# One-hot tables stored once in bfloat16 and loaded by the later edge passes of a graph network, with four-deep row buffers

## What was changed

- The first compgcn pass makes both one-hot matrices in bfloat16, stores them to two DRAM tables (2 KB per partition and step, each) and widens `hot` to float32 on ScalarE for its own use. All later passes load `hot` and widen it on ScalarE; the `gat` and `att` passes load `dhot` and use it in bfloat16.
- Every pass has four row buffers, indices brought by a DMA from SyncE, and steps unrolled by four.
- In the compgcn passes the product `comp` is kept in PSUM and read from there; the iota of the first pass stands in PSUM. In `att` the edge product with its bias and the exponentials stay in PSUM.
- The query table of `att` is split into three bfloat16 parts, 24 matmuls per step in place of 8 float32 ones.
- VectorE and others load both block numbers of a step together; in `gat` VectorE loads four at once (those of this step and of the earlier one).

```diff
+RING, TWO = 4, 2
...
+        m.edge_hots = dram("edge_hots", [P, STEPS, BATCH * P], BF16)
+        m.dst_hots = dram("dst_hots", [P, STEPS, BATCH * P], BF16)
...
-def pipeline(eng, *parts, per_turn=2):
+    def step(self):
+        return ds(self.total(1, 0), 1)
+
+
+def pipeline(eng, *parts, per_turn=RING):
...
+def blocks_of(nc, eng, m, n, before=0):
+
+    groups = ds(n.total(PAIR, -before), PAIR + before)
+    _, ids = nc.values_load_multi_w_load_instructions(m.block_tab[0:1, groups], engines=[eng.engine], min_val=0, max_val=NB - 1)
+    return ids
...
 class Gather:
 
 
     def __init__(self, nc, m, st, table, width):
         self.m, self.table = m, table
-        self.rows = st.pair_sb("rows", [P, BATCH, width])
-        self.index = st.pair_sb("index", [P, BATCH], I32)
-        self.index_set = st.pair("index_set")
-        self.gathered = st.pair("gathered")
+        self.rows = ring_sb(st, "rows", RING, [P, BATCH, width])
+        self.index = ring_sb(st, "index", RING, [P, BATCH], I32)
+        self.index_in = ring_sem(st, "index_in", RING)
+        self.gathered = ring_sem(st, "gathered", RING)
         self.passed = st.sem("passed")
 
-    def program(self, pool, rows_used, per=1):
-
-        def indices(n):
-            pool.wait_ge(rows_used[n.q], n.count(per, per))
-            pool.tensor_copy(self.index[n.q][:, :], self.m.src_i[:, n.items()]).then_inc(self.index_set[n.q], 1)
-
-        def gather(n, items):
-            for j in items:
+    def load_index(self, sp, used):
+
+        def part(n):
+            sp.wait_ge(used, n.total(1, 1))
+            sp.dma_start(self.index[n.q][:, :], self.m.src_i[:, n.items()]).then_inc(self.index_in[n.q], 16)
+        return part
+
+    def program(self, pool, used):
+
+        def gather(n):
+            pool.wait_ge(self.index_in[n.q], n.count(16, 16))
+            pool.wait_ge(used, n.total(1, 1))
+            pool.sem_inc(self.passed, 1)
+            for j in range(BATCH):
                 pool.indirect_dma_start(self.rows[n.q][:, j, :], None, self.table,
                                         bass.IndirectOffsetOnAxis(ap=self.index[n.q][:, j:j + 1], axis=0))\
                     .then_inc(self.gathered[n.q], 16)
 
-        def most(n):
-            pool.wait_ge(self.index_set[n.q], n.count(1, 1))
-            pool.sem_inc(self.passed, 1)
-            gather(n, range(BATCH - 2))
-
-        def rest(n):
-            gather(n, range(BATCH - 2, BATCH))
-
-
-        pipeline(pool, (1, most), (0, indices), (1, rest))
+        pipeline(pool, (0, gather))
 
     def wait(self, eng, n):
         eng.wait_ge(self.gathered[n.q], n.count(16 * BATCH, 16 * BATCH))
...
-
-    dve.wait_ge(summed[n.q], n.count(1, 1))
-    dve.tensor_tensor(hot[n.q][:, :, :], repeat(m.iota_row[:, :], BATCH), spread(m.dst_l[:, n.items()], P), ALU.is_equal)\
-        .then_inc(hot_made[n.q], 1)
-
...
-
-    q = n.q
...
-    act.activation(dhot[q][:, :], dst[q][:, :], ACT.Abs, bias=minus_row[:, 0:1]).then_inc(dst_far[q], 1)
-    act.wait_ge(dst_far[q], n.count(1, 2))
-    act.activation(dhot[q][:, :], dhot[q][:, :], ACT.Relu, scale=-1.0, bias=m.ones[:, 0:1]).then_inc(dst_hot[q], 1)
-
-
...
+
+
+    def __init__(self, m, st, ring):
+        self.m, self.ring = m, ring
+        self.half = ring_sb(st, "hot_half", TWO, [P, BATCH, P], BF16)
+        self.full = ring_sb(st, "hot", ring, [P, BATCH, P])
+        self.hot_in = ring_sem(st, "hot_in", TWO)
+        self.widened = st.sem("widened")
+
+    def start(self, act):
+        act.sem_inc(self.widened, TWO)
+
+    def load(self, sp):
+
+        def part(n):
+            q = n.of(TWO)
+            sp.wait_ge(self.widened, n.total(1, 1))
+            sp.dma_start(self.half[q][:, :, :].rearrange("p b e -> p (b e)").unsqueeze(1), self.m.edge_hots[:, n.step(), :])\
+              .then_inc(self.hot_in[q], 16)
+        return part
+
+    def widen(self, act, summed, per):
+
+        def part(n):
+            q = n.of(TWO)
+            act.wait_ge(self.hot_in[q], n.seen(TWO, 16, 16))
+            act.wait_ge(summed, n.total(per, per))
+            act.activation(self.full[n.of(self.ring)][:, :, :], self.half[q][:, :, :], ACT.Copy).then_inc(self.widened, 1)
+        return part
+
+    def wait(self, eng, n):
+        eng.wait_ge(self.widened, n.total(1, TWO + 1))
 
...
-def add_groups(dve, m, n, banks, width, added, acc, op=ALU.add):
-
-
-    for g in range(PAIR):
-        b = dve.value_load(m.block_tab[0:1, n.group(g)], min_val=0, max_val=NB - 1)
-        dve.wait_ge(added, n.total(PAIR, g + 1 + PAIR))
-        dst = acc[:, ds(b, 1), 0:width]
-        dve.tensor_tensor(dst, dst, place(banks, g, width).unsqueeze(1), op).then_inc(added, 1)
+def add_groups(nc, dve, m, n, banks, width, added):
+
+
+    for g, b in enumerate(blocks_of(nc, dve, m, n)):
+        dve.wait_ge(added, n.total(PAIR, g + 2 * PAIR))
+        dst = m.acc[:, ds(b, 1), 0:width]
+        dve.tensor_tensor(dst, dst, place(banks, g, width).unsqueeze(1), ALU.add).then_inc(added, 1)
 
 
 def wait_added(eng, n, added):
 
-    eng.wait_ge(added, n.total(PAIR, 1))
+    eng.wait_ge(added, n.total(PAIR, PAIR))
 
...
-        comp = st.pair_sb("comp_s", [P, BATCH, DIM])
-        hot = st.pair_sb("hot", [P, BATCH, P])
...
-        rel_ps, sum_ps = m.ps[0:2], m.ps[2:4]
+        rel_ps, sum_ps, iota = m.ps[0:2], m.ps[2:4], m.ps[6][:, 0:P]
+        comp = [m.ps[4 + q][:, :].rearrange("p (b d) -> p b d", b=BATCH) for q in range(TWO)]
...
+                def store_hots(n):
+                    q = n.of(TWO)
+                    sp.wait_ge(hot_made, n.total(1, 1))
+                    sp.dma_start(m.edge_hots[:, n.step(), :], half[n.q][:, :, :].rearrange("p b e -> p (b e)").unsqueeze(1))\
+                      .then_inc(hot_out[n.q], 16)
+                    sp.wait_ge(dst_hot, n.total(1, 1))
+                    sp.dma_start(m.dst_hots[:, n.step(), :], dhot[q][:, :].unsqueeze(1)).then_inc(dhot_out[q], 16)
...
+                def widen(n):
+                    act.wait_ge(hot_made, n.total(1, 1))
+                    act.wait_ge(summed, n.total(1, 1))
+                    act.activation(wide[n.of(TWO)][:, :, :], half[n.q][:, :, :], ACT.Copy).then_inc(hot_wide, 1)
...
+                def edge_hot(n):
+                    wait_past(dve, hot_out[n.q], n.count(16, 0))
+                    dve.wait_ge(hot_wide, n.total(1, 1))
+                    dve.tensor_tensor(half[n.q][:, :, :], repeat(iota, BATCH), spread(m.dst_l[:, n.items()], P), ALU.is_equal)\
+                        .then_inc(hot_made, 1)
...
-                    dve.tensor_tensor(comp[q][:, :, :], g.rows[q][:, :, :],
+                    dve.tensor_tensor(comp[q], g.rows[n.q][:, :, :],
                                       rel_ps[q][:, :].rearrange("p (b d) -> p b d", b=BATCH), ALU.mult)\
...
-                    pe.wait_ge(rel_hot[q], n.count(1, 2))
-                    pe.wait_ge(comp_made[q], n.count(1, 1))
+                    q = n.of(TWO)
+                    pe.wait_ge(rel_hot, n.total(1, TWO + 1))
+                    pe.wait_ge(comp_made, n.total(1, RING - 1))
...
-                pipeline(act, (1, pack), (1, bring), (2, fading), (2, power), (1, edge_to_dst), per_turn=RING)
+                hots.start(act)
+                pipeline(act, (1, pack), (1, bring), (0, hots.widen(act, summed, PAIR)), (2, fading), (2, power))
...
-                def edge_hot(n):
-                    dve.wait_ge(summed, n.total(PAIR, PAIR))
-                    dve.tensor_tensor(hot[n.q][:, :, :], repeat(iota, BATCH), spread(m.dst_l[:, n.items()], P), ALU.is_equal)\
-                        .then_inc(hot_made, 1)
+                earlier = []
...
                 def maxima(n):
                     q = n.of(TWO)
                     view = pick_ps[:, 0:BATCH * (HEADS + 1)].rearrange("p (b h) -> p b h", b=BATCH)
-                    ids = blocks_of(dve, n)
+                    first = n.turn is None and n.total(1, 0) == 0
+                    ids = blocks_of(nc, dve, m, n, 0 if first else PAIR)
+                    earlier[:], ids = ids[:-PAIR], ids[-PAIR:]
                     dve.wait_ge(picked, n.total(1, TWO + 1))
                     dve.tensor_scalar(pen[q][:, :].unsqueeze(2), view[:, :, HEADS:HEADS + 1], -1.0, -FAR, ALU.add, ALU.mult)\
                         .then_inc(penal, 1)
...
                 def add(g):
                     def part(n):
                         q = n.of(TWO)
-                        if g == 0:
-                            ids[:] = blocks_of(dve, n)
-                        b = ids[g]
+                        b = (earlier or blocks_of(nc, dve, m, n))[g]
+                        if g == PAIR - 1:
...
                 pipeline(dve, (2, maxima), (1, scan), (2, logits), (1, run_ends), (2, keep_fade), (3, add(0)), (2, messages),
-                         (3, add(1)), (0, edge_hot), per_turn=RING)
+                         (3, add(1)))
...
                 pe.sem_inc(picked, TWO)
                 pe.sem_inc(dst_rows, TWO)
```

(97 more changed lines are left out.)

391 lines of the change are left out of this document (200 added, 191 removed).

## The program it belongs to

```python
# 1: two relation-weighted layers (compgcn)
comp = x[src] * rel_emb[l][ridx]
agg_f = segment_sum(comp * norm * fmask, dst)      # and agg_b with bmask
x = relu(agg_f @ w_fwd[l] + agg_b @ w_bwd[l] + x @ w_loop[l])
# 2: messages from node and edge features (32 per edge), summed by dst
msg = relu(concat(x[src], edge_attr_32) @ msg_w1 + msg_b1)
# 3: three graph attention layers (8 heads; 256, 256 and 128 channels)
logits = leaky_relu(al_s[src] + al_d[dst])
e = exp(logits - segment_max(logits, dst)[dst])
out = segment_sum(e * xw[src], dst) / segment_sum(e, dst)
# 4: edge attention (8 heads), edge features of 64
score = exp(clip((K[src] * Q[dst] * E).sum(-1) / sqrt(8), -5, 5))
out = segment_sum(score * V[src], dst)
```

## The kernel as it stood

| | before |
|---|---|
| time, median of 3 (us) | 10514.3 (10507.4 to 10517.7) |
| the profiled execution: its time, its span (us) | 10513.7, 10511.4 |
| busy share: TensorE, its weight loads, VectorE, ScalarE, GpSimd | 68%, 59%, 50%, 18%, 63% |
| mean granted TensorE clock | 0.626 |
| GpSimd per step, busy + idle: first and second compgcn pass (us) | 11.3, 11.3 |
| the same: message pass, `att` pass (us) | 10.7, 10.7 |
| TensorE share busy, clock: 1000 to 2300 us (compgcn) | 61%, 0.59 |
| the same: 5500 to 6800 us (`gat`, 256 channels) | 79%, 0.67 |
| the same: 8600 to 9400 us (`gat`, 128 channels, and node work) | 76%, 0.51 |
| the same: 9400 to 10400 us (`att`) | 88%, 0.50 |
| TensorE matmuls of one `att` step: sums, query rows, edge products, transposes (us) | 3.5, 3.7, 2.0, 1.1 |

### Its profile

The page is one execution under the profiler, slowest core; times in us unless marked ns, Lnnn a source line. Parts: engine busy times, 40 slices in busy tenths (PEclk is TensorE's granted clock), DMA queues, the critical chain, the costliest instruction groups (busy, mean ns, idle before and its releaser), DMA issues. The chain is left out here.

```text
span 10511.4 us, 139346 instructions
## 1 busy us (share of the span) xinstructions
PE 7135.4 (68%) x31465; PEld 6194.0 (59%) x31466; DVE 5278.9 (50%) x13681; ACT 1896.1 (18%) x4610; POOL 6605.8 (63%) x6850
## 2 busy tenths in 40 slices
PE   0266666666665555547888877888877888688887
PEld 0256565555553444434666655666666777678887
DVE  1233332333332222234777765777756777544444
ACT  0000000000001111112222222222223333222222
POOL 0277775777773777713666634666627777367776
PEclk9855655555556777755666676666665555555555
DMA  0122221222221222203444423444424444244443
GB/s 9 43 58 59 57 59 40 62 59 57 58 54 38 60 60 60 60 21 97 142 141 141 141 85 119 141 141 141 141 64 111 113 111 113 56 116 120 120 120 102
DMA packets 685282, 917.39 MB, mean 87 GB/s; under 512 B 429785, under 2 KB 469403, under 8 KB 685094
## 3 DMA queue, kind: packets, MB, share of 16 engines
q0 software_dynamic: 233472, 500.97, 18.5%
q1 hardware_dynamic: 450726, 414.73, 13.2%
q10 hardware_dynamic: 1024, 1.05, 0.0%
HBM read 899.55 MB, written 17.37 MB: 87 GB/s over the span
## 5 line engine op out<-in xcount | busy, mean ns | idle before, releaser
L1502 POOL DMA_INDIRECT gat_rows<-xw_table,gat_index x2736 | 2590.4, 947 | 1933.8 <-issue 824.6
L1741 PE MATMUL bank<-gat_msg_s,gat_hot 128*128 128x264 f32 (+1 forms) x5472 | 1918.2, 522 | 106.7 <-DVE gat_msg_s L1651 106.6
L1741 PEld LDWEIGHTS bank<-gat_msg_s,gat_hot 128*128 128x128 f32 x5472 | 1394.9, 296 | 377.7 <-issue 110.7
L828 PE MATMUL bank<-gcn_rel,gcn_rhot 100*128 100x64 f32 x3648 | 836.3, 424 | 1019.7 <-DVE gcn_rhot L794 1019.7
L828 PEld LDWEIGHTS bank<-gcn_rel,gcn_rhot 100*128 100x128 f32 x3648 | 794.5, 330 | 1077.2 <-issue 588.3
L683 POOL DMA_INDIRECT gcn_rows<-x_table,gcn_index x912 | 1017.0, 1115 | 276.5 <-issue 257.0
L683 POOL DMA_INDIRECT gcn_rows<-in_x,gcn_index x912 | 1007.7, 1105 | 276.7 <-issue 257.4
L683 POOL DMA_INDIRECT msg_rows<-pre_table,msg_index x912 | 945.9, 1037 | 277.4 <-issue 258.2
L683 POOL DMA_INDIRECT att_rows<-pre_table,att_index x912 | 943.1, 1034 | 276.8 <-issue 254.2
L1719 PEld LDWEIGHTS bank<-gat_ends_s,gat_hot 128*128 128x128 f32 x5472 | 1004.3, 276 | 37.4 <-issue 4.2
L1719 PE MATMUL bank<-gat_ends_s,gat_hot 128*128 128x9 f32 x5472 | 950.1, 312 | 3.3 <-DVE gat_ends_s L1592 3.3
(11 more groups left out here) (293 smaller groups left out, 10442.0 us busy)
## 6 DMA issues: line engine op xcount, KB each, us to landing
gat_dst<-dst_rows SPq DMA_DIRECT2D x342, 512.0 KB
gcn_ids<-rel_rows SPq DMA_DIRECT2D x228, 400.0 KB
att_dst<-dst_rows SPq DMA_DIRECT2D x114, 512.0 KB, 4.0
gat_rows<-xw_table,gat_index POOLq DMA_INDIRECT x2736
att_attr<-in_edge_attr SPq DMA_DIRECT2D x228, 128.0 KB
gcn_rows<-in_x,gcn_index POOLq DMA_INDIRECT x912
gcn_rows<-x_table,gcn_index POOLq DMA_INDIRECT x912
msg_rows<-pre_table,msg_index POOLq DMA_INDIRECT x912
```

The source lines that it names most:

```text
L828: ins = pe.matmul(rel_ps[q][:, j * DIM:(j + 1) * DIM], rhot[q][:, j * P:(j + 1) * P], rel[:, :], start=True, stop=True)
L1502: pool.indirect_dma_start(rows[n.q][:, j, :], None, table, bass.IndirectOffsetOnAxis(ap=index[n.q][:, j:j + 1], axis=0))\
L1741: ins = pe.matmul(sum_ps[g][:, 0:wide], hot[n.q][:, g * GROUP + j, :], msg[q][:, g * GROUP + j, :], start=j == 0, stop=j == GROUP - 1)
```

## Measured

The edit saved 6.2% of the run time.

| | before | after |
|---|---|---|
| time, median (us) | 10516.0 (4 runs) | 9867.7 (9851.6 to 9869.6, 4 runs) |
| ratio after / before | | 0.9381, 95% interval 0.9365 to 0.9398 |
| span of the profiled execution (us) | 10511.4 | 9849.8 |
| busy share: TensorE, VectorE, ScalarE, GpSimd | 68%, 50%, 18%, 63% | 66%, 46%, 20%, 62% |
| mean granted TensorE clock | 0.626 | 0.668 |

The account below looks back on a forecast made before the run. GpSimd was taken to bound four of the seven edge passes, VectorE the gat passes. Gains of 180 + 80 + 55 + 170 less 10 made 475 us, so 10,040 us was predicted, range 9,830 to 10,220.

Parts of the forecast that it names:

- Four passes bound by GpSimd, gathers held up by the one-hot: Compgcn, message, last attention passes: GpSimd sets the pace, VectorE's all-SBUF one-hot write stretches gathers; steps fall to 10.0–10.5 us.
- The gather of 2.19 us: Kernel before: a gather overlapping VectorE's 1.22 us one-hot write, operands all in SBUF, took 2.19 us; undisturbed 0.94 us.
- The size of that gain: Over 114 steps each: 2 x 90 us in the compgcn passes, 80 in the message, 55 in the last attention pass.
- The index copies moved to a DMA: GpSimd-bound passes: the change moves the index copies to a DMA; no separate size was given.
- The gat passes: VectorE sets 11.8 us period; one-hot and exposed load go, 1.8 us stay exposed; 0.5 us a step, 170 us gained.
- The query table split into bfloat16 parts: Query table of the last attention pass: splitting it costs some 10 us.
- The way to a slower kernel: Gat passes wait on the widened table or half-clock TensorE: 13.3 us a step, 10,550 us; chance of slower 0.04.
- The bytes: Table loads in later passes: the two carry the bytes of the load they replace; no time was charged.

## Review

### Why the prediction was right, and where its terms were off

The forecast was 10,040 us, and 9,868 were measured: inside the range, with a gain of 648 us where 475 were forecast.

The main cause of the 648 us is that GpSimd's gathers are no longer held up by VectorE instructions that have both inputs in SBUF. In the two compgcn, the message and the last attention pass, which GpSimd bounds, the busy time of the 4 x 912 gathers fell by 421 us (means of 1105, 1115, 1037 and 1034 ns became 971, 971, 944 and 944). In the kernel before, moving only the iota input of the one-hot to PSUM in the two compgcn passes took 221 us off; in the changed kernel, making the one-hot on VectorE from SBUF in three passes added 197 us again. Of the other 95 us of the 516 that these passes gained, 38 are the index copies and 58 single idle times of GpSimd, of some 2.1 us, eight a pass, that only the kernel before has; what causes those is open. In the trace of the kernel before, the gathers held to the one-hot's end are too long by 392 us in all.

The kernel before holds its own comparison: 218 gathers start 0.05 to 1.0 us into a one-hot made from SBUF alone, and all are held, with a mean of 1.73 us; 107 start so into the one-hot of the gat passes, which is as long and has its iota in PSUM, and none takes over 0.95 us. The Trainium skill, "SBUF — State Buffer", section "Who interferes with whom", says that a VectorE instruction with two SBUF inputs contends with a GpSimd instruction that reads SBUF; the traces agree: a gather that started 0.26 us after such a write took 1.78 us in place of 0.94. The same section reports a probe in which `tensor_tensor` did not stall DMAs issued by GpSimd, and infers that building their descriptors does not meet it; these gathers, which read their indices from SBUF, were stalled, and here the measurement decides.

**Four passes bound by GpSimd, gathers held up by the one-hot: right.** The direction, the engine and the floor were read from the profile as they turned out. A message step was forecast at 10.0 us and took 9.99. The gather of 2.19 us, given as the effect of the one-hot, was that of two writes: it started inside the relation one-hot and was held through both. A gather that starts inside the one-hot alone is held for 2.0 us at most.

**The size of that gain, 315 us forecast, 516 measured: this is the term that was mis-sized.** It was 2 x 90 + 80 + 55 us, and the passes gave 143 + 153, 107 and 113. There are two reasons, of about the same weight. First, the steps of before were put at 11.3, 11.3, 10.7 and 10.7 us. Those are the gathers' busy time plus the idle time ahead of them; the index copies (22.4, 22.4, 22.3 and 31.7 us a pass), which the table says are in, were left out of the division. From the starts of the gathers the steps took 11.46, 11.54, 10.93 and 10.98 us, which is some 100 us over the four passes. Second, the steps of after were put too high where VectorE keeps work in SBUF: 10.5 us in the compgcn passes, measured 10.2, and 10.2 in the last one, measured 9.99, which is some 90 us. The last one was put at 10.2 for TensorE's sake, but it ended at GpSimd's floor.

**The index copies moved to a DMA: small.** Put back alone they cost 38 us over four passes, although they take 90 us of GpSimd's time in that run, since a copy between two gathers fills part of a gap that is there anyway. Four row buffers are worth nothing in these passes: with two the kernel took 9853.7 us (ratio 0.9377 against 0.9381).

**The gat passes, 170 us forecast, 150 measured: near in size, its mechanism right in part.** VectorE lost a 1.22 us write and a 1.09 us exposed load, and 1.8 us a step were forecast to be exposed ahead of the first instruction of the next part. The trace has 1.75 us there, but only 1.03 of them are the loads; 0.72 are a wait for TensorE's pick. That 1.75 and 1.8 agree is luck. The step fell by 0.53 us in the two wide passes (0.5 forecast). The third pass gained 27 us and not 57: the forecast gave it the 11.8 us step of the wide passes, but it took 10.22 us before, and GpSimd's floor is 9.99 us. Of the 27 us, 11 are seven more of GpSimd's 2 us idle times. The table itself was worth less than the write it removes: with the write back on VectorE, the gat passes lost some 43 us of their 150.

**The query table split into bfloat16 parts, 10 us forecast: 3 us.** From the last gather of the third gat pass to the first of the last attention pass it was 171.8 us before and 175.0 after. Even these 3 us are not shown to be the split's: with the split in place and only the index copies back on GpSimd it was 170.5 us.

**The way to a slower kernel did not come.** A step of 13.3 us in the gat passes, with TensorE held at half clock, was the strongest rival, put at 10,550 us. That number leaves out that the 170 us of gat gain would be lost too; with the forecast's own terms it is some 10,720. The granted clock rose there instead, from 0.68 to 0.74 in the first pass.

**The bytes: no cost, as forecast.** The first compgcn pass also stores both tables and moves 167 GB/s in place of 58, and takes 1162.7 us, as long as the second (1161.9), which stores nothing.

### What to carry to other kernels

Where GpSimd's gathers set the pace, look at their mean against their minimum (1105 ns against 940 here), and at which VectorE instruction the long ones start in; moving one of its inputs to PSUM, without moving or shortening the work, gave 221 us of the 648. Deeper buffers are worth trying only where the trace shows the engine waiting for a buffer. The load of four register values showed for 1.03 us a step behind a 0.43 us instruction and for 0.55 us with the 1.22 us one-hot put back ahead of it: here 1.22 us of work and 1.09 us of waiting left VectorE's step, 1.75 us of waits came in ahead of its next instruction, and the step got 0.53 us shorter.

### What the runs showed of the hardware

- A gather that starts inside a VectorE `tensor_tensor` with both inputs in SBUF ends 0.81 to 0.83 us after that instruction's end, whatever of it was left (3601.85 to 3602.67 in the run with the one-hot back in SBUF; 218 of 218 gathers in the kernel before). One that starts 0.13 us ahead of it, or within its first 0.05 us, runs its 0.94 us. With one input in PSUM, gathers inside it took 0.94 to 0.96 us:

```profile
4911.59 1.22 DVE L1577 TENSOR_TENSOR gat_hot<-bank,dst_l 128x1024 f32<-128x1024 f32 x1
4912.02 0.94 POOL L1502 DMA_INDIRECT gat_rows<-xw_table,gat_index  x1 [0.30 <-issue]
```

- The relation one-hot is a `tensor_scalar`, from an SBUF tensor and a column of one value per partition. A gather that starts inside it is held in the same way (167 of 169 in the changed kernel). But it also holds gathers that are under way: 57 that had started 0.12 to 0.47 us ahead of it ended 0.12 us after its end, 16 us in all. No run moved one of its inputs, so which of them matters is not shown.
- The gathers have a floor: 0.944 us and 0.305 us of issue, 9.99 us for eight. Three passes with quite different work (message, third gat, last attention) ended within 0.01 us of it.
- The clock that TensorE is granted did not follow its busy share. In the last attention pass it was busy 87% of the time at 0.50 before (the lower of its two levels, 1.2 GHz, throughout), and 70% at 0.64 after, with the float32 query matmuls (3.7 us a step) replaced by 24 bfloat16 ones (1.4 us). Stretches of the two passes, before and then after: start and end us, length, busy us (and instructions) of TensorE, its weight loads, VectorE, ScalarE and GpSimd, then the clock, the DMA share and GB/s:

```profile
4856.00:6200.00 1344.00, 1076.94 (x4808) 865.96 (x4808) 1040.67 (x3132) 393.59 (x1132) 864.17 (x912) 0.68 0.48 142
...
9228.00:10492.00 1264.00, 1100.60 (x5016) 1066.47 (x5016) 605.97 (x1141) 348.12 (x457) 974.94 (x1025) 0.50 0.43 118
```

```profile
4461.00:5790.00 1329.00, 1036.52 (x4960) 849.80 (x4961) 939.95 (x3089) 274.08 (x1040) 862.72 (x912) 0.74 0.51 144
...
8679.00:9830.00 1151.00, 801.07 (x5928) 759.39 (x5928) 471.26 (x1026) 197.32 (x343) 860.69 (x912) 0.64 0.50 130
```

What gave the clock back there was not isolated by a run; GpSimd bounds that pass, so the clock did not set its time.
